# A decoder layer with 64 experts: a half-height matmul in place of a zero-padded one, and the final sum through SBUF

## The chip, the cores and the metric

The kernel runs on one core of a Trainium2 chip. The metric is the device time of one execution in microseconds, as the median of the runs shown. The core has a matrix engine (TensorE, PE), three engines for elementwise work (VectorE or DVE, ScalarE or ACT, GpSimd or POOL), a queue engine (SyncE, SP) that issues most transfers, and 16 DMA engines that move data between the chip's memory (DRAM) and the on-chip SBUF. TensorE has its weights loaded by a separate instruction (PEld in the profile) ahead of each matmul, and accumulates in PSUM.

## The reference

One pre-norm decoder layer on 4 x 512 tokens of 512 features, all in float32:

```python
x = x + self_attention(layernorm(x))            # 16 heads, window of 128, rope, W_out and a bias
x = x + cross_attention(layernorm(x), context)  # 32 heads, rms-normed q and k
x = x + moe(layernorm(x))
# moe: 64 experts, the best 8 for each token, capacity 256 tokens for an expert
h = silu(xe @ gate_proj) * (xe @ up_proj)       # [256, 512] @ [512, 192]
ye = h @ down_proj                              # [256, 192] @ [192, 512]
out[token] += ye * weight                       # scattered back and summed over the 8 experts
```

## The kernel before

The kernel runs four stages, one after the other, each a block that all engines enter and leave together: self-attention, cross-attention, routing (`route`) and the experts (`experts`). The change lies in `experts` alone.

The expert loop takes one expert after the other. For expert e, GpSimd gathers its 256 token rows by two indirect transfers (L1499), TensorE transposes them (`turn`, L1659), and `up` multiplies them by the gate and up weights, 36 matmuls of 256 columns. ScalarE and VectorE form silu(gate) * up, and `down` multiplies that by the down weights. Two GpSimd transfers (L1510) then add the weighted rows into DRAM: those of even experts into `out`, which holds the layer's residual, those of odd experts into a second array, `odd_sum`. At the end `out += odd_sum` has to be done: 2048 rows of 512 floats, 4 MB each.

Every product is made of three float32r matmuls, since each operand is split into a high part and the remainder (`hh`/`hl` for the inner activations, `dh`/`dl` for the down weights). The helper `product` (L72 to L74) issues high by high, low by high and high by low. The inner size of an expert is 192 = 128 + 64. The first 128 rows go through `product`. For the last 64 rows (R = 64) the array's height of 128 is used twice over by L1681: `hh` holds the high activations in both halves, `dh` the high weights in rows 0 to 63 and their remainder in rows 64 to 127, so that one matmul gives two of the three terms. L1682 gives the third, `hl` by `dh`: it too takes all 128 rows, and rows 64 to 127 of `hl` are zero. A memset of GpSimd (L1515) zeroes them once, ahead of the first gather, and TensorE waits for it (`s_zero`, L1685) before its first transpose.

So `down` issues for each half j of the tokens five matmuls of 512 columns, L72, L73, L74, L1681, L1682, twice for an expert. On TensorE the order for step e is `up(e)`, `turn(e+1)`, `down(e-1)`. Weights come in by SP in a ring of four buffers (`raw`, `rawd`), issued when VectorE is done with the buffer.

The final sum is GpSimd's: it waits for all scattered adds (`st_y`), and issues four transfers from DRAM to DRAM that add as they go (L1528), 1 MB each, and waits for them. When all engines are at the end of a block, SP clears the semaphores of the stage (L66), one instruction each.

Of the kernel before, what the change touches and what calls it, by code (L numbers as in the profile page):

```python
# [5 lines left out]
F32 = mybir.dt.float32  # L6
# [4 lines left out]
ALU = mybir.AluOpType  # L11
# [3 lines left out]
P = 128  # L15
B, S, D = 4, 512, 512
T = S // P
NT = B * T
# [3 lines left out]
E, I, TOPK = 64, 192, 8  # L22
CAP = 256
CT = CAP // P
# [1387 lines left out]
def experts(nc, ident, token, target, xn3, weights_of, odd_sum, out):  # L1412

    R = I - P
    RING, DL = weights_of.AHEAD, 2
    PIECES = 4
    out_pieces, odd_pieces = [a.rearrange("(i n) d -> i n d", i=PIECES) for a in (out, odd_sum)]
    with ExitStack() as ctx:
        m = Phase(nc, ctx, "ex")
        raw, rawd, ld_w, ld_d = weights_of.raw, weights_of.rawd, weights_of.ld_w, weights_of.ld_d  # L1420
# [9 lines left out]
        hh = m.sb("hh", [P, 2, 2, CAP], F32R)  # L1430
        hl = m.sb("hl", [P, 2, 2, CAP], F32R)
        y = m.sb("y", [P, RING, CT, D])
        bx = [m.ps(f"bx{i}", [P, C, P]) for i in range(2)]
        ba = [m.ps(f"ba{i}", [P, 2, CAP]) for i in range(2)]
        bb = [m.ps(f"bb{i}", [P, CAP]) for i in range(2)]
# [1 line left out]

        ld_g = [m.sem(f"ld_g{k}") for k in range(RING)]
        st_y = [m.sem(f"st_y{k}") for k in range(RING)]
        st_out, s_zero = m.sem("st_out"), m.sem("zero")  # L1440
        counters = []

        def counter(name):
# [19 lines left out]
        def loop(eng, first, step, last):  # L1463

            first()
            for e in range(RING + 1):
                step(e, e % RING, e // RING)
            with eng.Fori(1, ROUNDS) as r:
                for k in range(1, RING + 1):
                    step(RING * r + k, k % RING, r + k // RING)  # L1470
            for e in range(RING * ROUNDS + 1, E):
                step(e, e % RING, e // RING)
            last()
# [6 lines left out]
        @block.sync  # L1480
        def _(sp):
            def step(e, k, r):
                if not isinstance(e, int) or e < E - RING:
                    wait(sp, s_wl, 2 * e + 2)
                    weights_of.load_gate_up(sp, e + RING, k)
                    wait(sp, s_dl, DL * e + DL)
                    weights_of.load_down(sp, e + RING, k)

            loop(sp, lambda: None, step, lambda: None)

        @block.gpsimd
        def _(pool):
            def gather(e):
                if e >= RING:
                    pool.wait_ge(s_yA, START + e - RING + 1)
                    pool.wait_ge(s_yD, START + e - RING + 1)
                for j in range(CT):
                    at = CT * e + j
                    pool.indirect_dma_start(out=xg[:, e % RING, j, :], out_offset=None, in_=xn3,  # L1499
                                            in_offset=bass.IndirectOffsetOnAxis(token[:, at:at + 1], 0))\  # L1500
                        .then_inc(ld_g[e % RING], 16)

            def add(e):
                pool.wait_ge(s_yA, START + e + 1)
                pool.wait_ge(s_yD, START + e + 1)
                if e > 1:
                    pool.wait_ge(st_y[(e - 2) % RING], 16 * CT * ((e - 2) // RING + 1))
                for j in range(CT):
                    at = CT * e + j
                    pool.indirect_dma_start(out=odd_sum if e % 2 else out, out_offset=bass.IndirectOffsetOnAxis(target[:, at:at + 1], 0),  # L1510
                                            in_=y[:, e % RING, j, :], in_offset=None, bounds_check=NT * P - 1,
                                            oob_is_err=False, compute_op=ALU.add)\
                        .then_inc(st_y[e % RING], 16)

            pool.memset(hl[R:2 * R, :, 1].bitcast(F32), 0.0).then_inc(s_zero, 1)  # L1515
            gather(0)
            gather(1)
            for e in range(E):
                if e + 2 < E:
                    gather(e + 2)  # L1520
                if e >= 2:
                    add(e - 2)
            add(E - 2)
            add(E - 1)
            for k in range(RING):
                pool.wait_ge(st_y[k], 16 * CT * E // RING)
            for i in range(PIECES):
                pool.dma_start(out_pieces[i], odd_pieces[i], accum_op=ALU.add, max_dma_last_dim=8192).then_inc(st_out, 16)  # L1528
            pool.wait_ge(st_out, 16 * PIECES)

        def weight_parts(i, k):

# [62 lines left out]
        @block.vector  # L1595
        def _(dve):
            def weights(e, i, k):
                dve.wait_ge(s_wh, START + 2 * e + 2)
                for src, hi, lo in weight_parts(i, k):
                    dve.tensor_tensor(lo, src, hi.bitcast(F32), ALU.subtract).then_inc(s_wl, 1)  # L1600

            def down_weights(e, i, k):
                dve.wait_ge(s_dh, START + 2 * e + 1)
                dve.tensor_tensor(dl[:, i], rawd[:, k, 0], dh[:, i, 0].bitcast(F32), ALU.subtract).then_inc(s_dl, 1)
                dve.wait_ge(s_dh, START + 2 * e + 2)
                dve.tensor_tensor(dh[R:2 * R, i, 1], rawd[0:R, k, 1], dh[0:R, i, 1].bitcast(F32),
                                  ALU.subtract).then_inc(s_dl, 1)

            def tokens(e, i):
                for j in range(CT):  # L1610
                    dve.wait_ge(s_xh, START + CT * e + j + 1)
                    at = slice(j * P, (j + 1) * P)
                    dve.tensor_tensor(xl[:, i, :, at], bx[j][:], xh[:, i, :, at].bitcast(F32), ALU.subtract).then_inc(s_xl, 1)  # L1613

            def inner(e, i):
                dve.wait_ge(s_sg, START + 2 * e + 2)
                dve.tensor_tensor(h[:, i, 0], ba[i][:, 1], sg[:, i, 0], ALU.mult).then_inc(s_h, 1)
                dve.tensor_tensor(h[0:R, i, 1], bb[i][R:2 * R], sg[0:R, i, 1], ALU.mult).then_inc(s_h, 1)

            def inner_low(e, i):  # L1620
                dve.wait_ge(s_hh, START + 3 * e + 2)
                dve.tensor_tensor(hl[:, i, 0], h[:, i, 0], hh[:, i, 0].bitcast(F32), ALU.subtract).then_inc(s_hl, 1)
                dve.tensor_tensor(hl[0:R, i, 1], h[0:R, i, 1], hh[0:R, i, 1].bitcast(F32), ALU.subtract).then_inc(s_hl, 1)

            def store(e, k, r):
                dve.wait_ge(s_dn, START + 2 * e + 2)
                if not isinstance(e, int) or e >= RING:
                    dve.wait_ge(st_y[k], 16 * CT * r)
                dve.tensor_scalar(y[:, k, 1], by[1][:], xg[:, k, 1, gate_of(e)], None, ALU.mult).then_inc(s_yD, 1)

            def first():
                weights(0, 0, 0)
                tokens(0, 0)
                down_weights(0, 0, 0)

            def step(e, k, r):
                ahead = not isinstance(e, int) or e < E - 1
                i = k % 2
                if ahead:
                    weights(e + 1, 1 - i, (k + 1) % RING)  # L1640
                inner(e, i)
                if ahead:
                    tokens(e + 1, 1 - i)
                inner_low(e, i)
                if not isinstance(e, int) or e > 0:
                    store(e - 1, (k - 1) % RING, r - (k == 0))
                if ahead:
                    down_weights(e + 1, 1 - i, (k + 1) % RING)

            loop(dve, first, step, lambda: store(E - 1, (E - 1) % RING, (E - 1) // RING))  # L1650

        @block.tensor
        def _(pe):
# [17 lines left out]
            def down(e, i):  # L1671
                pe.wait_ge(s_dl, START + 2 * e + 2)
                pe.wait_ge(s_hh, START + 3 * e + 3)
                pe.wait_ge(s_hl, START + 2 * e + 2)
                for j in range(CT):
                    wait(pe, (s_yA, s_yD)[j], e)
                    at = slice(j * P, (j + 1) * P)
                    product(pe, by[j][:], lambda c: hh[:, i, 0, at], lambda c: hl[:, i, 0, at], lambda c: dh[:, i, 0],
                            lambda c: dl[:, i], 1, stop=False)

                    pe.matmul(by[j][:], hh[:, i, 1, at], dh[:, i, 1], start=False, stop=False)  # L1681
                    pe.matmul(by[j][:], hl[:, i, 1, at], dh[:, i, 1], start=False, stop=True).then_inc(s_dn, 1)  # L1682

            def first():
                pe.wait_ge(s_zero, 1)  # L1685
                turn(0, 0, 0)

            def step(e, k, r):
# [91 lines left out]
```

## Time and profile before

| | us |
|---|---|
| median of 3 runs | 1782.93 (1781.84 to 1784.24) |
| the profiled execution | 1782.93 |
| its span, first to last instruction | 1781.1 |
| TensorE busy, of the span | 1478.7 (83%) |
| VectorE busy | 1109.2 (62%) |
| ScalarE busy | 1049.9 (59%) |
| GpSimd busy | 610.0 (34%) |
| expert loop, first gather to last matmul | 1239.75 to about 1740 |
| final sum, issue of L1528 to its last landing | 1750.37 to 1773.4 |

The profiled execution took 1782.93 us, 1.8 us more than its span, and is itself the median of the three. A row of a timeline gives a start, a duration, the engine, the line, what is written and read, and the shape. For a matmul the form `128*128` is the height and width of the array that it uses, and `128x512` the rows and columns that stream through. Matmuls are pipelined: where one is recorded with 0.39 us and the next starts 0.23 us later, 0.23 us is what it costs on the engine. The chain of waits gives each step with the time until the next one, and so that cost.

### The profile page before, as it was taken

To read this page: it belongs to the slowest core of one execution; us is meant where nothing else is said; L and a number is where in the kernel's file an instruction comes from. 1 tells how busy PE (TensorE), PEld (TensorE's weight loads), DVE (VectorE), ACT (ScalarE), POOL (GpSimd) and SP (SyncE) were. 2 spreads that over 40 slices of the span, in tenths; PEclk is the share of its full clock that TensorE was granted. 3 is DMA by queue.
4 is the path that set the end of the run, shared out by engine and by line. 5 is a ranking of instruction groups with operands and counts; after the bars stand their busy time and mean duration, and the time that the engine had idled before them with its cause. 6 is when DMAs were issued, how large, how long until landed. Compare 5 with 4: busy or idle time off the path is not lost. (4 is left out here: it accounts for less than half of the span.)

```text
span 1781.1 us, 30293 instructions
## 1 busy us (share of the span) xinstructions
PE 1478.7 (83%) x10066; PEld 1123.2 (63%) x10066; DVE 1109.2 (62%) x2035; ACT 1049.9 (59%) x2046; POOL 610.0 (34%) x436
## 2 busy tenths in 40 slices
PE   3988898988859798798887989435999999999990
PEld 2777676777747426525633842315899999999990
DVE  4667676667636426624813642577788888888880
ACT  3555455555534793694586479003677777777770
POOL 2444343444410000000000000021477777777772
PEclk9999999999979999999989989555899999999995
DMA  5000000000010002002002000421799999999986
GB/s 210 1 19 19 19 19 25 13 25 13 13 53 11 1 1 96 1 1 96 1 1 78 18 1 1 158 110 41 219 298 294 299 298 299 300 295 295 288 189 119
DMA packets 83620, 188.65 MB, mean 106 GB/s; under 512 B 13561, under 2 KB 13817, under 8 KB 83008
## 3 DMA queue, kind: packets, MB, share of 16 engines
q0 software_dynamic: 29248, 72.53, 18.3%
q1 hardware_dynamic: 53696, 113.74, 18.3%
q8 instruction: 71, 1.16, 0.3%
q10 hardware_dynamic: 576, 0.98, 0.2%
q14 instruction: 29, 0.24, 0.0%
HBM read 139.34 MB, written 55.05 MB: 109 GB/s over the span
## 5 line engine op out<-in xcount | busy, mean ns | idle before, releaser
L893 ACT ACTIVATE stage<-xa_ring 128x1024 f32<-128x1024 f32 x256 | 239.0, 1041 | 22.5 <-PE xa_ring L1115 22.5
L273 POOL TENSOR_TENSOR sa_prob<-sa_prob,sa_rinv 128x1024 f32<-128x1024 f32 x64 | 121.2, 1893 | 244.1 <-DVE sa_rinv L436 244.1
L793 POOL TENSOR_TENSOR xa_ve<-xa_mv,xa_eps 128x4 f32<-128x4 f32 x8 | 1.6, 200 | 581.0 <-DVE xa_mv L915 581.0
L1499 POOL DMA_INDIRECT ex_xg<-xn,token x128 | 172.1, 1345 | 82.9 <-issue 63.3
L331 ACT ACTIVATE sa_prob<-sa_sc_ps,sa_nmax 128x256 f32<-128x256 f32 x256 | 117.8, 473 | 110.9 <-DVE sa_nmax L423 110.9
L1127 PE MATMUL xa_out<-stage,xa_v 128*17 128x512 f32 x1024 | 139.7, 617 | 21.7 <-ACT stage L893 13.2
L72 PE MATMUL ex_ba<-ex_xh,ex_wh 128*128 128x256 f32 x512 | 150.6, 294 | 3.7 <-DVE ex_xl L1613 3.7
L74 PE MATMUL ex_ba<-ex_xh,ex_wl 128*128 128x256 f32 x512 | 145.8, 285 | 0.0
L73 PE MATMUL ex_ba<-ex_xl,ex_wh 128*128 128x256 f32 x512 | 145.7, 285 | 0.0
L1600 DVE TENSOR_TENSOR ex_wl<-ew_raw,ex_wh 128x1024 fp32r<-128x1024 f32 (+1 forms) x128 | 116.9, 955 | 35.9 <-ACT ex_wh L1543 35.9
L1031 DVE COPY xa_oT<-xa_out 128x512 f32<-128x512 f32 x32 | 22.1, 692 | 164.5 <-PE xa_out L1127 164.5
L423 DVE TENSOR_REDUCE sa_nmax<-sa_sc_ps 128x2 f32<-128x512 f32 x128 | 83.0, 687 | 65.7 <-PE sa_sc_ps L568 65.7
L1510 POOL DMA_INDIRECT out_dram<-ex_y,target x64 | 103.0, 1609 | 23.1 <-issue 23.1
L72 PEld LDWEIGHTS ex_ba<-ex_xh,ex_wh 128*128 128x128 f32 x512 | 98.6, 193 | 19.4 <-issue 19.4
L1510 POOL DMA_INDIRECT odd_sum<-ex_y,target x64 | 102.8, 1606 | 22.5 <-issue 18.9
L1543 ACT ACTIVATE ex_wh<-ew_raw 128x1024 fp32r<-128x1024 f32 (+1 forms) x128 | 100.2, 831 | 7.8 <-PEq L1450 7.8
L1104 PE MATMUL xa_ring<-ident,xa_stack 128*128 128x128 f32 x512 | 75.7, 290 | 32.8 <-DVE xa_stack L966 11.9
L1115 PE MATMUL xa_ring<-xa_qT,xa_kT 64*128 64x512 f32 x512 | 97.8, 461 | 5.6 <-DVE xa_qT L974 2.9
L1115 PEld LDWEIGHTS xa_ring<-xa_qT,xa_kT 64*128 64x128 f32 x512 | 40.2, 192 | 97.1 <-issue 92.7
L73 PEld LDWEIGHTS ex_ba<-ex_xl,ex_wh 128*128 128x128 f32 x512 | 99.0, 193 | 0.0
L74 PEld LDWEIGHTS ex_ba<-ex_xh,ex_wl 128*128 128x128 f32 x512 | 98.9, 193 | 0.0
L1104 PEld LDWEIGHTS xa_ring<-ident,xa_stack 128*128 128x128 f32 x512 | 61.4, 149 | 51.7 <-issue 25.2
(222 smaller groups left out, 4295.1 us busy)
## 6 DMA issues: line engine op xcount, KB each, us to landing
ew_raw<-in_L_ffn_gate_proj_dram SPq DMA_DIRECT2D x64, 384.0 KB, 5.7
ew_raw<-in_L_ffn_up_proj_dram SPq DMA_DIRECT2D x64, 384.0 KB, 7.6
ew_rawd<-in_L_ffn_down_proj_dram SPq DMA_DIRECT2D x64, 256.0 KB, 5.1
ew_rawd<-in_L_ffn_down_proj_dram SPq DMA_DIRECT2D x64, 128.0 KB, 6.5
sa_x<-in_x_dram SPq DMA_DIRECT2D x16, 256.0 KB, 2.7
x<-sa_x SPq DMA_DIRECT2D x16, 256.0 KB, 2.0
stage<-in_ctx_dram SPq DMA_DIRECT2D x16, 256.0 KB, 3.4
stage<-x SPq DMA_DIRECT2D x16, 256.0 KB, 4.4
```

Source lines behind the costliest of these rows:

```text
L72: pe.matmul(out, hi_l(c), hi_r(c), start=(c == 0), stop=False)
L73: pe.matmul(out, hi_l(c), lo_r(c), start=False, stop=False)
L74: last = pe.matmul(out, lo_l(c), hi_r(c), start=False, stop=(stop and c == chunks - 1))
L273: pool.tensor_tensor(prob[:, 4 * g:4 * g + 4, :], prob[:, 4 * g:4 * g + 4, :], rinv[:, 4 * g:4 * g + 4].unsqueeze(2).to_broadcast([P, 4, 2 ...
L331: act.activation(prob[:, h, :], sc_ps[p][:, i, :], ACT.Exp, bias=nmax[:, h:h + 1], accum_out=rsum[:, h:h + 1]).then_inc(s_ex[p], 1)
L893: act.activation(prob[:, u // 2 % 2, 2 * (u % 2):2 * (u % 2) + 2, :], ring[u % 3][:], ACT.Exp, scale=D2 ** -0.5).then_inc(s_ex[u % 3], 1)
L1104: last = pe.transpose(turn_banks[q % 2][:, a, :], stack[:, 2 * (4 * q + a):2 * (4 * q + a) + 2, :].bitcast(F32) .rearrange("p h w -> p (h ...
L1115: last = pe.matmul(ring[u % 3][:, i, :], kT[half, pair, kt * P:(kt + 1) * P], qT[half, pair, :], start=True, stop=True)
L1127: last = pe.matmul(out_ps[32 * i:32 * i + D2 + 1, :], v[:, kt, 4 * g + i, :], prob[:, w % 2, i, :], start=(kt == 0), stop=(kt == T - 1))
L1499: pool.indirect_dma_start(out=xg[:, e % RING, j, :], out_offset=None, in_=xn3, in_offset=bass.IndirectOffsetOnAxis(token[:, at:at + 1], 0))\
L1510: pool.indirect_dma_start(out=odd_sum if e % 2 else out, out_offset=bass.IndirectOffsetOnAxis(target[:, at:at + 1], 0), in_=y[:, e % RING, ...
L1600: dve.tensor_tensor(lo, src, hi.bitcast(F32), ALU.subtract).then_inc(s_wl, 1)
```

## The change

It has two parts. In the first the matmul L1682 takes rows 0 to 63 alone, of `hl` and of `dh`; so the zeroes are needed no more, and the memset, its semaphore and TensorE's wait for it go. In the second the final sum moves from GpSimd to SP and VectorE. SP waits for the scattered adds, loads `out` in four pieces of 1 MB into a new SBUF buffer (`even`) and `odd_sum` in four pieces into the weight buffers, which are free by then. VectorE adds each piece when both its loads have landed, and SP stores it to `out`. The partition p holds rows 16p to 16p + 15, and a piece is 4 of these rows, 8 KB in one run. Seven more semaphores are made, and so cleared, than before.

```diff
@@ experts
-    out_pieces, odd_pieces = [a.rearrange("(i n) d -> i n d", i=PIECES) for a in (out, odd_sum)]
+    out_pieces, odd_pieces = [a.rearrange("(p i n) d -> p i (n d)", p=P, i=PIECES) for a in (out, odd_sum)]
...
+        even = m.sb("even", [P, PIECES, NT // PIECES * D])
+        piece = NT // PIECES * D
+        odd = [flat[:, i * piece:(i + 1) * piece] for flat in (
+            rawd[:].rearrange("p k c d -> p (k c d)"), raw[:].rearrange("p k n c f -> p (k n c f)")) for i in range(2)]
...
-        st_out, s_zero = m.sem("st_out"), m.sem("zero")
+        ld_sum = [m.sem(f"ld_sum{i}") for i in range(PIECES)]
+        s_sum = [m.sem(f"sum{i}") for i in range(PIECES)]
+        st_out = m.sem("st_out")
@@ sync (SP)
-            loop(sp, lambda: None, step, lambda: None)
+            def last():
+                for k in range(RING):
+                    sp.wait_ge(st_y[k], 16 * CT * E // RING)
+                for i in range(PIECES):
+                    sp.dma_start(even[:, i], out_pieces[:, i]).then_inc(ld_sum[i], 16)
+                    sp.dma_start(odd[i], odd_pieces[:, i]).then_inc(ld_sum[i], 16)
+                for i in range(PIECES):
+                    sp.wait_ge(s_sum[i], 1)
+                    sp.dma_start(out_pieces[:, i], even[:, i]).then_inc(st_out, 16)
+                sp.wait_ge(st_out, 16 * PIECES)
+
+            loop(sp, lambda: None, step, last)
@@ gpsimd (POOL)
-            pool.memset(hl[R:2 * R, :, 1].bitcast(F32), 0.0).then_inc(s_zero, 1)
             gather(0)
...
-            for k in range(RING):
-                pool.wait_ge(st_y[k], 16 * CT * E // RING)
-            for i in range(PIECES):
-                pool.dma_start(out_pieces[i], odd_pieces[i], accum_op=ALU.add, max_dma_last_dim=8192).then_inc(st_out, 16)
-            pool.wait_ge(st_out, 16 * PIECES)
@@ vector (DVE)
-            loop(dve, first, step, lambda: store(E - 1, (E - 1) % RING, (E - 1) // RING))
+            def last():
+                store(E - 1, (E - 1) % RING, (E - 1) // RING)
+                for i in range(PIECES):
+                    dve.wait_ge(ld_sum[i], 32)
+                    dve.tensor_tensor(even[:, i], even[:, i], odd[i], ALU.add).then_inc(s_sum[i], 1)
+
+            loop(dve, first, step, last)
@@ tensor (PE), down
-                    pe.matmul(by[j][:], hl[:, i, 1, at], dh[:, i, 1], start=False, stop=True).then_inc(s_dn, 1)
+                    pe.matmul(by[j][:], hl[0:R, i, 1, at], dh[0:R, i, 1], start=False, stop=True).then_inc(s_dn, 1)
@@ tensor (PE), first
-                pe.wait_ge(s_zero, 1)
```

On TensorE the end of `down` for one expert and the start of `up` for the next stand like this before (`ex_by` is the PSUM tile of the down product, `ex_ba` that of the gate and up product; the last column is the shape written):

```order
L1681 MATMUL ex_by<-ex_dh,ex_hh 128x512
L1682 MATMUL ex_by<-ex_dh,ex_hl 128x512
L72 MATMUL ex_by<-ex_dh,ex_hh 128x512
L73 MATMUL ex_by<-ex_dl,ex_hh 128x512
L74 MATMUL ex_by<-ex_dh,ex_hl 128x512
L1681 MATMUL ex_by<-ex_dh,ex_hh 128x512
L1682 MATMUL ex_by<-ex_dh,ex_hl 128x512
L72 MATMUL ex_ba<-ex_xh,ex_wh 128x256
```

And now, where L1698 and L1699 are the lines that were L1681 and L1682:

```order
L1698 MATMUL ex_by<-ex_dh,ex_hh 128x512
L1699 MATMUL ex_by<-ex_dh,ex_hl 128x512
L72 MATMUL ex_by<-ex_dh,ex_hh 128x512
L73 MATMUL ex_by<-ex_dl,ex_hh 128x512
L74 MATMUL ex_by<-ex_dh,ex_hl 128x512
L1698 MATMUL ex_by<-ex_dh,ex_hh 128x512
L1699 MATMUL ex_by<-ex_dh,ex_hl 128x512
L72 MATMUL ex_ba<-ex_xh,ex_wh 128x256
```

Nothing has moved: as many matmuls in the same order, with the same shape written. What differs does not stand in these rows, since it is the number of rows that L1699 reads: the array height that it is given is 64, and that of all its neighbours 128. The same goes for all 64 experts.

On SP the end of the expert stage before, from its last load of weights (L66 is the clearing of semaphores):

```order
L1211 DMA ew_rawd<-in_L_ffn_down_proj_dram 64x512
L1418 UNCONDITIONAL_BRANCH
L63 UNCONDITIONAL_BRANCH
L66 ISA x25
L62 UNCONDITIONAL_BRANCH
L63 UNCONDITIONAL_BRANCH
L66 ISA x8
```

And now:

```order
L1499 DMA ex_even<-out_dram 128x2048
L1500 DMA ew_rawd<-odd_sum 128x2048
L1499 DMA ex_even<-out_dram 128x2048
L1500 DMA ew_rawd<-odd_sum 128x2048
L1499 DMA ex_even<-out_dram 128x2048
L1500 DMA ew_raw<-odd_sum 128x2048
L1499 DMA ex_even<-out_dram 128x2048
L1500 DMA ew_raw<-odd_sum 128x2048
L1503 DMA out_dram<-ex_even 128x2048 x4
L1418 UNCONDITIONAL_BRANCH
L63 UNCONDITIONAL_BRANCH
L66 ISA x32
```

Eight loads, then four stores, came in behind the last load of weights, and the stage clears 32 semaphores in place of 25. GpSimd's four transfers L1528, which stood behind its last scattered adds, are gone; four additions of VectorE (L1665) stand behind its last L1629.

## Rows read from the trace of the kernel before

**Rows 1.** Page: the span of the profiled execution.
```profile
span 1781.1 us, 30293 instructions
```

**Rows 2.** Windows of the expert loop: busy us by engine, clock, DMA share, GB/s.
```profile
1500.00:1700.00 200.00, 200.00 (x1424) 184.31 (x1424) 174.17 (x293) 157.37 (x320) 156.70 (x106) 1.00 1.05 295
```

**Rows 3.** Chain of waits, one expert turn: start us, us, what.
```profile
1378.15 0.87 PE ex_bx L1659 x8
...
1381.09 0.23 PE ex_by L1682
1381.32 0.21 PE ex_ba L72
1381.52 0.12 PE ex_ba L73
...
1385.72 0.87 PE ex_bx L1659 x8
```

**Rows 4.** Line L1682: duration ns min/median/max, first and last start us, form.
```profile
L1682 PE MATMUL ex_by<-ex_dh,ex_hl x128: 387/388/398, 1266.3 to 1739.6; 128*128 128x512 f32 x128
```

**Rows 5.** TensorE timeline, full then 32-column tiles: start us, us, what.
```profile
117.91 0.40 PE L74 MATMUL sa_pr_ps<-sa_wh,sa_xl 128*128 128x512 f32 x1
118.23 0.32 PE L552 MATMUL sa_out_ps<-sa_pT,sa_v 128*32 128x128 f32 x4
```

**Rows 6.** Timeline of TensorE, full tiles (L1135) then 64-row tiles (L1115).
```profile
621.75 0.33 PE L1135 MATMUL xa_b<-ident,xa_oT 128*128 128x128 f32 x1
...
621.92 0.49 PE L1135 MATMUL xa_b<-ident,xa_oT 128*128 128x128 f32 x3
...
622.13 0.27 PE L1135 MATMUL xa_b<-ident,xa_oT 128*128 128x128 f32 x1
622.34 0.51 PE L1115 MATMUL xa_ring<-xa_qT,xa_kT 64*128 64x512 f32 x2
```

**Rows 7.** Chain of waits at the end; landings of line L1528.
```profile
1744.13 5.62 DMA odd_sum<-ex_y,target
...
1750.37 3.46 POOL out_dram L1528 x4
...
DMA to landing us min/median/max: 8.3/14.7/21.3
```

**Rows 8.** Lines L1418 (end of a block) and L66: count, ns min/median/max, starts.
```profile
L1418 POOLq DRAIN  x1: 5037/5037/5037, 1773.5 to 1773.5; - x1
...
L66 SPq EVENT_SEMAPHORE_RANGE_CLEAR  x171: 25/30/49, 23.9 to 1780.8; - x171
```

**Rows 9.** Windows: two other stages, the final sum.
```profile
8.00:28.00 20.00, 0.73 (x4) 0.71 (x4) 13.44 (x13) 10.64 (x5) 1.68 (x4) 1.00 1.01 387
1160.00:1168.00 8.00, 6.41 (x23) 2.48 (x20) 3.42 (x11) 0.00 (x0) 0.00 (x0) 0.78 1.05 408
1753.00:1773.00 20.00, 0.00 (x0) 0.00 (x0) 0.00 (x0) 0.00 (x0) 0.83 (x1) 0.50 0.98 203
```

**Rows 10.** SyncE timeline and windows in the routing stage.
```profile
1142.00 0.34 SPq L1274 DMA_DIRECT2D ro_consts<-consts_dram  x1
...
1142.00:1144.00 2.00, 0.00 (x0) 0.00 (x0) 1.96 (x16) 0.00 (x0) 0.67 (x2) 0.50 0.43 81
...
1170.00:1172.00 2.00, 0.00 (x0) 0.00 (x0) 1.97 (x2) 0.00 (x0) 0.99 (x1) 0.59 0.06 24
```

**Rows 11.** Line L1279 (4 MB store) and line L167 (VectorE, 2048 columns).
```profile
L1279 SPq DMA_DIRECT2D odd_sum<-ro_zero x1: 586/586/586, 1151.1 to 1151.1; - x1
...
DMA to landing us min/median/max: 20.2/20.2/20.2
...
L167 DVE TENSOR_TENSOR sa_ol<-sw_raw_out,sa_oh x1: 2292/2292/2292, 21.3 to 21.3; 128x2048 fp32r<-128x2048 f32 x1
```

**Rows 12.** Timeline of GpSimd at the start of the expert stage.
```profile
1238.87 0.52 POOL L1515 MEMSET ex_hl<- 64x512 f32 x1 [56.97 <-POOLq L1450]
1239.75 1.24 POOL L1499 DMA_INDIRECT ex_xg<-xn,token  x1 [0.36 <-issue]
```

## The prediction

> **What bounds the kernel now.** I read the page first, for the span of 1781.1 us [rows 1]; the profiled execution took 1782.93 us, which is also the median of the three runs, so a change of the span goes to the time as it is. Then the windows over the expert loop: from 1500 to 1700 us TensorE is busy for 200.00 of 200 us, at full clock, VectorE for 174, ScalarE for 157, GpSimd for 157 [rows 2]. Nothing but TensorE bounds the loop there, and it has no gap in which new work of its own could hide. The chain of waits confirms it: all its steps in the loop are TensorE's, and one turn, from the transposes of one expert to those of the next, takes 1385.72 - 1378.15 = 7.57 us [rows 3]. In it a matmul of 512 columns costs 0.23 us and one of 256 columns 0.12 us. The other place is the end: the chain goes from the last scattered add (landed at 1744.13 + 5.62 = 1749.75) to the four adding transfers, the first issued at 1750.37, the last landing 21.3 us after its issue [rows 7], and then nothing but the end of the block up to 1781.1. So there are two things to price: what the half-height matmul does to a full TensorE, 128 times, and the end.
>
> **The half-height matmul.** It saves no time by its size: a matmul costs its columns (0.23 us for 512, 0.12 for 256 [rows 3]), and the 512 stay. What is new is its neighbours. L1682 was 128 rows high like all around it [rows 4]; now it is a 64-row tile between full ones, in each expert twice, so the array changes shape four times for an expert. The trace of before has such changes elsewhere. In self-attention a full matmul of 512 columns started at 117.91, and the next, in 32-column tiles, at 118.23 [rows 5]: 0.32 us in place of 0.23, so 0.09 us more. In cross-attention full transposes start 0.11 us apart (of the three from 621.92 the last one is at 622.13), but the first 64-row matmul after them starts at 622.34, 0.21 us on: 0.10 us more [rows 6]. And the first matmul in a new shape is longer as well, as its weights are not loaded beside the matmul before it: the transpose behind a change is recorded with 0.33 us against 0.27, and the next one starts 0.17 us later in place of 0.11, so 0.06 us more [rows 6]; the pair of 64-row matmuls that loads two tiles' weights at once shows 0.51 us, against the 0.388 us of L1682 [rows 4, 6].
>
> The array-shape rule stands in the Trainium skill, TensorEngine Tiling (Array Packing), section Key Properties: changing the tiling mode, not just the tile, drains the engine. The 0.09 and 0.10 us of the rows above agree with it: by that rule all four changes of an expert cost, and none of them is free.
>
> The sum for one expert: four changes at 0.095 us (the mean of 0.09 and 0.10) are 0.38 us. Of the four weight loads that now stand bare, the one ahead of `up` was bare before: its first matmul L72 costs 0.21 us where its followers cost 0.12 [rows 3]. Three are new, at 0.055 us: 0.165 us. Together 0.545 us for an expert, times 64 is 34.9 us, all of it on the chain, since TensorE is never idle there. No other engine gets later: they wait for TensorE, and a turn of 8.1 us gives them and the transfers more room.
>
> Bounds. From below: one 64-row matmul alone between full ones, on the same rows as they use, does not stand in the trace, and could be taken at nothing, like any other matmul: 0. With the changes of shape alone it is 4 x 64 x 0.09 = 23 us. From above: 0.10 for the change and 0.12 for the load (0.51 - 0.39), four times for 64 experts, 56 us. I take 34.9, by the nearest rows: a full matmul of 512 columns for the change, a single full tile for the load.
>
> **The final sum.** Before, from the landing at 1749.75 [rows 7] to the last landing, just before GpSimd's next instruction at 1773.5 [rows 8] and so near 1773.4, it took 23.6 us; the transfers ran at a DMA share of 0.98 and 203 GB/s, counted once for the 4.19 MB added [rows 9]. Now 8.39 MB are loaded and 4.19 MB stored by the same 16 engines. Loads of SP ran at 387 GB/s between 8 and 28 us, and the store of zeros at 408 GB/s, each with a DMA share over 1 [rows 9], so the engines were full and the two kinds add: 8.39/0.387 = 21.7 us and 4.19/0.408 = 10.3 us. To that comes the way from the wait to the first bytes: SP issued at 1142.00, and the window 1142 to 1144 has a share of 0.43, so bytes moved for the last 0.9 us of it [rows 10]: 1.2 us with the wait. And the way from the last bytes to the landing: the 4 MB store was issued at 1151.1 and landed 20.2 us later, at 1171.3, while the window 1170 to 1172 has a share of 0.06, so its bytes ended near 1170.1 [rows 10, 11]: 1.1 us. The additions of VectorE take 2.3 us each (128x2048 in 2.292 us [rows 11]). None is on the way: all eight loads are queued before the first store, so the first three stores (7.7 us) run behind the last load, while the fourth piece is added. If that cover were gone, 2.3 us would show. The new waits hold up nothing else: SP's last load of weights and VectorE's last L1629 stand ahead of them. The end of the sum: 1749.75 + 1.2 + 21.7 + 10.3 + 1.1 = 1784.05, 10.7 us later than now.
>
> **Behind the sum.** From the last landing to the end of the span it was 7.7 us, and 5.04 of them are one instruction: GpSimd's DRAIN at the end of the block, which starts at 1773.5, when its wait for the transfers is over [rows 8]. Now GpSimd has nothing to wait for there and comes to its DRAIN once its last scattered add is issued, soon after 1744.13 [rows 7], so it lies beside the sum of 34 us: 5.0 us less. Seven more semaphores are cleared by SP, at 30 ns each [rows 8] 0.2 us. Net -4.8. If the DRAIN is not spent there but stays at the end, these 5.0 us are lost again.
>
> **The start.** The memset of 0.52 us stood ahead of the first gather, which began at 1239.75 [rows 12], and with that gather the chain of the stage begins. Without it the gather starts at least 0.5 us earlier: -0.5. TensorE's wait for the zeroes costs nothing, since it waits for the gather anyway. The new semaphores have no start value to be set.
>
> **The sum:** +34.9 + 10.7 - 4.8 - 0.5 = +40.3 us. 1782.93 + 40.3 = 1823 us.
>
> **The rivals.**
> *A change of shape costs more* (0.22 us, all four): 1782.9 + 56 + 5.4 = 1844 us. For it speaks the 0.51 us of the 64-row pair; against it, that this pair loads two tiles.
> *It costs nothing here*, as both shapes begin at row 0 and the same accumulation goes on: 1782.9 + 5.4 = 1788 us, and the whole loss is in the sum. Against it speak both changes that rows show; for it only that none of them is this one.
> *The transfers of the sum go slowly.* Reads of 8 KB at a step of 32 KB in DRAM are not in the trace. At the 203 GB/s of the adding transfers, 12.58 MB take 62 us in place of 32: 1853 us.
> *Faster.* A 64-row tile leaves half of the array free: in cross-attention two such matmuls are recorded within one entry of 0.51 us [rows 6], so they run side by side. If L1682 ran beside its neighbour, 128 matmuls at 0.23 us would go, 29 us: 1782.9 - 29.4 + 5.4 = 1759 us. It would decide where the matmul after L1682 starts less than 0.2 us behind it. Against it: the neighbour needs all 128 rows, so also those that L1682 holds.
>
> **How the numbers follow.** The forecast 0.64, dearer changes 0.15, free changes 0.09, slow transfers 0.08, side by side 0.04. The forecast's own range is 1806 to 1840: 23 us for the changes alone at the low end, 51 (0.2 us each) at the high end, and for the sum between the peak of loads and some 300 GB/s. The range to hold 8 times in 10 leaves out the free and the side-by-side cases and most of the slow transfers: 1805 to 1846 us. About 0.2% or 3.6 us is what a measurement can tell from no change. Faster has the 0.04 of its case; a free change with a quicker sum could come within 0.2%: 0.03; slower 0.93.
>
> **What would show it.** In the chain of waits of the changed kernel one turn should take 8.1 us in place of 7.57, with the steps after L1698 and after L1699 longer, and the steps between L72, L73 and L74 as before. L1699's form should read 64*128, and its mean be near 0.44 us. The eight loads should move at about 390 GB/s, the last store land near 34 us after the last scattered add, and GpSimd's DRAIN start some 2 us after its last scattered add is issued, with the span's end some 3 us behind the last landing. I am wrong if the turn stays at 7.57 us, if the DRAIN is still last, or if the sum takes twice as long.

## The result

The changed kernel takes 1835.59 us (median, 1833.61 to 1843.49) against 1783.59 us before (1781.84 to 1789.80). The ratio is 1.0297, with a 95% interval of 1.0263 to 1.0331: 52 us slower. Forecast were 1823 us and slower, with 1805 to 1846 us as the range. The sign and the two causes of the loss in the loop (changes of shape and bare weight loads) came as forecast; the loss was 52 us where 40 were forecast, as one term was mis-sized.

The profiled execution of the changed kernel took 1835.34 us. Its page gives the span and the busy times:

```profile
span 1833.4 us, 30310 instructions
...
PE 1529.5 (83%) x10066; PEld 1120.1 (61%) x10066; DVE 1123.8 (61%) x2039; ACT 1057.9 (58%) x2046; POOL 608.8 (33%) x431
```

The span is 52.3 us longer than in [rows 1]. Three differences of start times make it up, each read in both traces:

| stretch | before | changed | difference |
|---|---|---|---|
| start of the span to the first gather | 1239.75 | 1242.23 | +2.5 |
| first gather to the issue of the last scattered add | 504.4 | 549.5 | +45.1 |
| from there to the end of the span | 37.0 | 41.6 | +4.7 |

The first is no part of the change: the stages before the experts are the same code, and over the ten traces of this study the first gather starts anywhere from 1237.9 to 1254.8 us. The other two are the change's two parts, 49.8 us together, inside the ratio's interval of 47 to 59 us.

**The loop.** Windows of the changed kernel, one over the loop and two over the final sum (busy us of PE, PEld, DVE, ACT, POOL, then clock, DMA share, GB/s):

```profile
1500.00:1700.00 200.00, 200.00 (x1303) 166.29 (x1301) 160.63 (x266) 146.10 (x291) 143.03 (x97) 1.00 1.01 271
1802.50:1820.00 17.50, 0.00 (x0) 0.00 (x0) 6.88 (x3) 0.00 (x0) 0.00 (x0) 0.50 1.01 408
1820.00:1829.00 9.00, 0.00 (x0) 0.00 (x0) 2.29 (x1) 0.00 (x0) 0.00 (x0) 0.50 1.01 428
```

TensorE is recorded busy for 200.00 us of 200 as in [rows 2], but with 1303 matmuls in place of 1424: each costs more. A busy engine can be a slowed one. The transfers fell to 271 GB/s, since each expert's are spread over a longer turn. In the chain of waits the transposes of two experts stand at

```profile
1424.79 0.87 PE ex_bx L1676 x8
...
1433.08 0.87 PE ex_bx L1676 x8
```

so a turn takes 8.29 us against 7.57 in [rows 3]: 0.73 us more, 62 or 63 times, is 45 us. Where in the turn it sits, the timeline of TensorE shows (start, duration, line, form):

```profile
1434.48 0.40 PE L1698 MATMUL ex_by<-ex_dh,ex_hh 128*128 128x512 f32 x1
1434.80 0.50 PE L1699 MATMUL ex_by<-ex_dh,ex_hl 64*128 64x512 f32 x1
1435.23 0.50 PE L72 MATMUL ex_by<-ex_dh,ex_hh 128*128 128x512 f32 x1
1435.57 0.40 PE L73 MATMUL ex_by<-ex_dl,ex_hh 128*128 128x512 f32 x1
1435.81 0.39 PE L74 MATMUL ex_by<-ex_dh,ex_hl 128*128 128x512 f32 x1
1436.04 0.40 PE L1698 MATMUL ex_by<-ex_dh,ex_hh 128*128 128x512 f32 x1
1436.36 0.50 PE L1699 MATMUL ex_by<-ex_dh,ex_hl 64*128 64x512 f32 x1
1436.79 0.39 PE L72 MATMUL ex_ba<-ex_xh,ex_wh 128*128 128x256 f32 x1
1437.02 0.28 PE L73 MATMUL ex_ba<-ex_xl,ex_wh 128*128 128x256 f32 x1
```

From L1698 to L1699 it is 0.32 us in place of 0.23, from L1699 to L72 0.43, from that L72 to L73 0.34, and from L73 to L74 0.24, as ever. Again from L1698 to L1699 0.32, from L1699 to the first L72 of `up` 0.43, and from that to L73 0.23. Before, this last step took 0.19 us:

```profile
1698.97 0.35 PE L72 MATMUL ex_ba<-ex_xh,ex_wh 128*128 128x256 f32 x1
1699.16 0.28 PE L73 MATMUL ex_ba<-ex_xl,ex_wh 128*128 128x256 f32 x1
```

The excesses of one turn are 0.09 + 0.20 + 0.11 + 0.09 + 0.20 + 0.04 = 0.73 us, the whole difference. L1699 itself is recorded with 0.50 us, where [rows 4] had 0.388, and its form is 64*128:

```profile
L1699 PE MATMUL ex_by<-ex_dh,ex_hl x128: 492/500/502, 1269.0 to 1787.7; 64*128 64x512 f32 x128
```

The timeline of the weight loads (PEld) shows where the time goes:

```profile
1434.25 0.19 PEld L1698 LDWEIGHTS ex_by<-ex_dh,ex_hh 128*128 128x128 f32 x1
1434.80 0.18 PEld L1699 LDWEIGHTS ex_by<-ex_dh,ex_hl 64*128 64x128 f32 x1 [0.36 <-issue]
1435.23 0.19 PEld L72 LDWEIGHTS ex_by<-ex_dh,ex_hh 128*128 128x128 f32 x1 [0.25 <-issue]
1435.34 0.19 PEld L73 LDWEIGHTS ex_by<-ex_dl,ex_hh 128*128 128x128 f32 x1
```

Between full tiles a load starts with the matmul ahead of it: the load for L1698 at 1434.25, 0.23 us before L1698 itself. L1699's load starts at 1434.80, together with L1699, and L72's at 1435.23, together with L72. The time before each of the two loads fits an engine that first runs empty; the load itself then stands in the open, with no matmul beside it. Behind them L73's load, in an unchanged shape, is ahead again.

**The end.** The chain of waits (start, us, what):

```profile
1791.76 5.75 DMA odd_sum<-ex_y,target
1797.58 0.34 SPq L1499
...
1801.12 19.28 DMA ew_raw<-odd_sum
1820.42 2.29 DVE ex_even L1665
```

and the stores of SP, their landings, and the end of the block:

```profile
1807.30 15.77 SPq L1503 DMA_DIRECT2D out_dram<-ex_even  x4
...
DMA to landing us min/median/max: 7.5/11.8/15.6
...
L1418 POOLq DRAIN  x1: 9748/9748/9748, 1790.1 to 1790.1; - x1
...
L1418 SPq COMPARE_BRANCH  x1: 38/38/38, 1830.2 to 1830.2; - x1
```

The last add lands at 1797.51, the eight loads are issued from 1797.58, the last piece is added at 1820.42, and SP's wait for the stores ends at 1830.2: 32.7 us, against 23.6 before. The bytes flow at 408 and 428 GB/s in the windows above. GpSimd's DRAIN is recorded from 1790.1, 1.7 us ahead of the issue of the last add, and is over 9.7 us later, long before the sum is; from the last landing to the end of the span it is 3.2 us, where it was 7.7.

### The profile page after: what moved, and what is told of

Same layout as the page of the kernel before. It is cut to its first block and busy times, and to the rows that moved or that the text cites. A ratio compares the mean times of both kernels' runs of the same rounds, so it can differ in the third digit from the quotient of the medians.

```text
span 1833.4 us, 30310 instructions
## 1 busy us (share of the span) xinstructions
PE 1529.5 (83%) x10066; PEld 1120.1 (61%) x10066; DVE 1123.8 (61%) x2039; ACT 1057.9 (58%) x2046; POOL 608.8 (33%) x431
## 5 line engine op out<-in xcount | busy, mean ns | idle before, releaser
L72 PE MATMUL ex_ba<-ex_xh,ex_wh 128*128 128x256 f32 x512 | 152.9, 299 | 3.7 <-DVE ex_xl L1624 3.7
L74 PE MATMUL ex_ba<-ex_xh,ex_wl 128*128 128x256 f32 x512 | 145.9, 285 | 0.0
L73 PE MATMUL ex_ba<-ex_xl,ex_wh 128*128 128x256 f32 x512 | 145.5, 284 | 0.0
L1527 POOL DMA_INDIRECT odd_sum<-ex_y,target x64 | 102.7, 1605 | 23.6 <-issue 19.2
L72 PEld LDWEIGHTS ex_ba<-ex_xh,ex_wh 128*128 128x128 f32 x512 | 98.5, 192 | 19.7 <-issue 19.7
L1115 PE MATMUL xa_ring<-xa_qT,xa_kT 64*128 64x512 f32 x512 | 98.3, 463 | 5.6 <-DVE xa_qT L974 2.9
L1115 PEld LDWEIGHTS xa_ring<-xa_qT,xa_kT 64*128 64x128 f32 x512 | 40.4, 193 | 98.2 <-issue 93.8
L73 PEld LDWEIGHTS ex_ba<-ex_xl,ex_wh 128*128 128x128 f32 x512 | 99.3, 194 | 0.0
L74 PEld LDWEIGHTS ex_ba<-ex_xh,ex_wl 128*128 128x128 f32 x512 | 98.9, 193 | 0.0
L1569 ACT ACTIVATE ex_sg<-ex_ba 128x256 f32<-128x256 f32 x64 | 24.6, 385 | 122.2 <-PE ex_bb L74 122.2
```

The lines of the kernel that those rows point to most:

```text
L72: pe.matmul(out, hi_l(c), hi_r(c), start=(c == 0), stop=False)
L73: pe.matmul(out, hi_l(c), lo_r(c), start=False, stop=False)
L74: last = pe.matmul(out, lo_l(c), hi_r(c), start=False, stop=(stop and c == chunks - 1))
L1115: last = pe.matmul(ring[u % 3][:, i, :], kT[half, pair, kt * P:(kt + 1) * P], qT[half, pair, :], start=True, stop=True)
```

## Experiments

Timed ratios are against the kernel before, run beside them; turns (the mean over the loop) and stretches are read in each run's trace. The edits of e1, e3, e4, e7, e5 and e10 stand in the kernel before. All expectations were written with the changed kernel's trace at hand.

| run | edit | ratio (95%) | turn, us | last add's issue to the end, us |
|---|---|---|---|---|
| before | | 1 | 7.57 | 37.0 |
| changed | both parts | 1.0297 (1.0263 to 1.0331) | 8.29 | 41.6 |
| e1_half_only | half-height matmul alone | 1.0275 (1.0243 to 1.0307) | 8.29 | 36.8 |
| e2_sum_only | sum through SBUF alone | 1.0027 (1.0009 to 1.0045) | 7.57 | 41.4 |
| e3_rows96 | L1682 over 96 rows | 1.0003 (0.9985 to 1.0022) | 7.57 | 36.3 |
| e4_half_grouped | half height, the two of an expert together | 1.0106 (1.0073 to 1.0140) | 7.87 | 37.0 |
| e7_full_grouped | the same order, full height | 1.0015 (0.9996 to 1.0033) | 7.57 | 37.3 |
| e5_wait_on_sp | SP waits for the adding transfers | 0.9995 (0.9973 to 1.0017) | 7.56 | 34.2 |
| e10_wait_on_sp_2 | the same again | 0.9995 (0.9980 to 1.0011) | 7.57 | 34.1 |
| e9_even_early | e2, with `out` loaded earlier | 1.0022 (1.0004 to 1.0040) | 7.56 | 40.8 |

**One part at a time.** e1 is the kernel before with this edit, and without the memset and the wait for it:

```diff
-                    pe.matmul(by[j][:], hl[:, i, 1, at], dh[:, i, 1], start=False, stop=True).then_inc(s_dn, 1)
+                    pe.matmul(by[j][:], hl[0:R, i, 1, at], dh[0:R, i, 1], start=False, stop=True).then_inc(s_dn, 1)
```

> The kernel before with the half-height matmul alone (no zeroes, no memset); the final sum stays with the adding transfers. Theory, now that the changed kernel's chain shows 0.43 us behind each half-height matmul: an expert's turn has four changes of shape at about 0.10 us and three bare weight loads at about 0.10 us, 0.71 us for an expert, so +45 us on before, and about 8.28 us for a turn in place of 7.57. The forecast's own prices (bare load 0.055 us) would give +35 us. Rival: the half-height matmul costs nothing by itself and the loop is slower since the buffers moved in SBUF or the weights' transfers changed with the new sum: then this kernel is as fast as before.

Measured: 1832.09 us beside 1785.28 us for before, 47 us slower by the medians, 43 to 55 by the ratio's interval. In its chain of waits the transposes stand at

```profile
1435.47 0.87 PE ex_bx L1658 x8
...
1443.76 0.87 PE ex_bx L1658 x8
```

8.29 us apart, so the whole loss of the loop is this edit's. The forecast's price for the bare load, 8.1 us for a turn, does not fit, and the rival is out: the buffers and the weight transfers are here as before.

e2 is the changed kernel with the full-height matmul, the memset and its wait put back:

```diff
+            pool.memset(hl[R:2 * R, :, 1].bitcast(F32), 0.0).then_inc(s_zero, 1)
...
-                    pe.matmul(by[j][:], hl[0:R, i, 1, at], dh[0:R, i, 1], start=False, stop=True).then_inc(s_dn, 1)
+                    pe.matmul(by[j][:], hl[:, i, 1, at], dh[:, i, 1], start=False, stop=True).then_inc(s_dn, 1)
```

> The kernel before with the final sum through SBUF alone; the matmul L1682 keeps its 128 rows and the zeroes. Theory: the end from the last scattered add's landing to the end of the span takes 36 us in place of 31.4, so +4.5 us, and the turn stays at 7.57 us. Rival: the loss of the loop belongs to the sum part (its 32 KB buffer, or the queue it takes): then most of the 52 us is here.

Measured: +0.27%, 1.6 to 8 us by the interval, with a turn of 7.57 us and an end 4.5 us longer. The two parts add up to the whole: 2.75% and 0.27% for 2.97%.

**Is it the height, or the shape?**

```diff
-                    pe.matmul(by[j][:], hl[:, i, 1, at], dh[:, i, 1], start=False, stop=True).then_inc(s_dn, 1)
+                    pe.matmul(by[j][:], hl[0:96, i, 1, at], dh[0:96, i, 1], start=False, stop=True).then_inc(s_dn, 1)
```

> The kernel before with L1682 over 96 rows in place of 128 (rows 64 to 95 are the zeroes), 128 times. Theory: the price is for the change of the array's shape, and 96 rows are still given the full array (form 96*128), so the time is that of before within 0.2%. Rival: reading fewer rows than the neighbours is what costs, whatever the shape: then +20 to +45 us as with 64 rows.

Measured: no difference. Line L1682 in its trace, load and matmul, and the transposes in its chain:

```profile
L1682 PEld LDWEIGHTS ex_by<-ex_dh,ex_hl x128: 187/188/188, 1269.0 to 1742.3; 96*128 96x128 f32 x128
L1682 PE MATMUL ex_by<-ex_dh,ex_hl x128: 391/392/396, 1269.2 to 1742.5; 96*128 96x512 f32 x128
...
1434.05 0.87 PE ex_bx L1659 x8
...
1441.61 0.87 PE ex_bx L1659 x8
```

The 128 matmuls take 96 rows and last 0.392 us, against 0.388 in [rows 4], and the turn is 7.56 us. Taking 96 rows between neighbours of 128 costs nothing, so it is not the smaller number of rows as such that costs. The form reads 96*128 and not 128*128, so the row does not show that these matmuls are given the array in its full height, as the theory has it; what is shown is that no step around them is longer.

**How often does the shape change?** In e4 the half-height matmuls of both halves stand behind one another:

```diff
                 for j in range(CT):
...
                     pe.matmul(by[j][:], hh[:, i, 1, at], dh[:, i, 1], start=False, stop=False)
-                    pe.matmul(by[j][:], hl[0:R, i, 1, at], dh[0:R, i, 1], start=False, stop=True).then_inc(s_dn, 1)
+                for j in range(CT):
+                    at = slice(j * P, (j + 1) * P)
+                    pe.matmul(by[j][:], hl[0:R, i, 1, at], dh[0:R, i, 1], start=False, stop=True).then_inc(s_dn, 1)
```

> The half-height matmul alone, as in e1, but the two of an expert stand behind one another at the end of the down step, so the shape changes twice for an expert in place of four times. Theory: two changes at 0.10 us and one bare load at 0.10 us (the other, ahead of the up step, was bare before), 0.3 us for an expert: +20 us on before. If each half-height matmul costs by itself (0.35 us each, whatever stands beside it), it is +45 us as in e1.

Measured: +1.06%, 19 us, and 7.87 us for a turn. Its timeline of TensorE around the two, and the transposes and the pair in its chain:

```profile
1435.21 0.39 PE L1679 MATMUL ex_by<-ex_dh,ex_hh 128*128 128x512 f32 x1
1435.53 0.73 PE L1682 MATMUL ex_by<-ex_dh,ex_hl 64*128 64x512 f32 x2
1436.19 0.39 PE L72 MATMUL ex_ba<-ex_xh,ex_wh 128*128 128x256 f32 x1
1436.41 0.28 PE L73 MATMUL ex_ba<-ex_xl,ex_wh 128*128 128x256 f32 x1
...
1432.89 0.87 PE ex_bx L1658 x8
...
1435.60 0.66 PE ex_by L1682 x2
...
1440.76 0.87 PE ex_bx L1658 x8
```

From L1679, the full one, to the first L1682 it is 0.32 us. From there to L72 it is 0.66 us. The entry of the pair lasts 0.73 us, and the 128 matmuls of the line are recorded with 0.39 to 0.50 us. Taking the 0.39 for the second of a pair, since it stands behind its like, and the 0.50 for the first, as L1699 has it, the second starts some 0.34 us behind the first, and L72 some 0.32 behind the second. So a change of shape costs 0.09 us above 0.23 each time, and the first matmul in a new shape some 0.10 us above 0.23, though the one behind it has the same tile: that is the bare load. And L72 to L73 is 0.22 us, where it was 0.19 before. For the expert: 2 x 0.09 + 0.10 + 0.03 = 0.31 us, and the turn is longer by 0.30. The loss goes with the number of changes and not with the number of half-height matmuls, which is the same as in e1.

The control for the order alone, with 128 rows in the lines above:

> The control of e4: the two matmuls L1682 of an expert stand behind one another at the end of the down step, but over 128 rows as before. Theory: without a change of shape the order costs nothing, and the time is that of before within 0.2%; then the 20 us of e4 are its two changes of shape and its bare load. Rival: the new order delays the product of the first half, and ScalarE and GpSimd with it: some us slower.

Measured: 1.0015 (0.9996 to 1.0033), which does not exclude up to 6 us more, but its turn is that of before to 0.01 us,

```profile
1430.92 0.87 PE ex_bx L1659 x8
...
1438.50 0.87 PE ex_bx L1659 x8
```

and first gather to last add's issue takes 504.2 us (504.4 before). The order costs nothing in the loop.

**The DRAIN of GpSimd.** A part of the forecast was that this wait goes for free once GpSimd has nothing to wait for. It can be had without the sum through SBUF:

```diff
-            pool.wait_ge(st_out, 16 * PIECES)
...
-            loop(sp, lambda: None, step, lambda: None)
+            loop(sp, lambda: None, step, lambda: sp.wait_ge(st_out, 16 * PIECES))
```

> The kernel before, full-height matmuls and the adding transfers of GpSimd, with one edit: SP waits for their landing in place of GpSimd, so that GpSimd comes to its DRAIN right after it has issued them. Theory: the DRAIN of 5.0 us, which now follows the last landing, runs beside the transfers of 20 us, and the time falls by 4 to 5 us (ratio 0.9975). Rival: the DRAIN ends only after the last of GpSimd's own transfers has landed, and then takes its 5 us all the same: no change.

> The kernel of e5 once more, since its trace had the end 2.7 us shorter than before (28.6 us from the landing of the last scattered add to the end of the span, against 31.4) while its timed ratio, 0.9995 with 0.9973 to 1.0017, could not tell this from nothing. Theory: the shorter end is in every execution, so the trace shows 28.6 us again and the ratio lies near 0.9985. Rival: it was chance of one execution, and this trace shows some 31 us.

Neither timing tells it from before. Their traces agree with one another, e5 first, then e10 (span; issue of the last scattered add and the time to its landing; the DRAIN at the block's end; the end of SP's wait for the transfers):

```profile
span 1784.0 us, 30293 instructions
...
1749.76 5.58 DMA odd_sum<-ex_y,target
...
L1418 POOLq DRAIN  x1: 24264/24264/24264, 1757.2 to 1757.2; - x1
...
L1418 SPq COMPARE_BRANCH  x1: 38/38/38, 1779.0 to 1779.0; - x1
```

```profile
span 1776.4 us, 30293 instructions
...
1742.26 5.79 DMA odd_sum<-ex_y,target
...
L1418 POOLq DRAIN  x1: 23962/23962/23962, 1749.9 to 1749.9; - x1
...
L1418 SPq COMPARE_BRANCH  x1: 38/38/38, 1771.4 to 1771.4; - x1
```

From the last add's issue to the end it is 34.2 and 34.1 us, where the five traces that have GpSimd wait for the transfers show 36.3 to 37.3. The DRAIN is recorded from 1757.2, beside the issues of the four transfers, and lasts 24 us: it did not vanish, it ends some 2.4 us after the last transfer's landing (1757.2 + 24.3 = 1781.5 against 1779.0 in e5, 1773.9 against 1771.4 in e10). So in e5 neither the theory nor the rival held as it was put: the gain in the trace is about 2.7 us, half of the 5, as the DRAIN waits for GpSimd's own transfers and then takes 2.4 us in place of 5.0. In e10 the trace bore out the theory, with 28.4 us from the landing of the last add to the end, where e5 had 28.7 and before 31.4. In time the gain is not shown: 2.7 us are 0.15%, inside both intervals, as is no gain at all.

**Filling the time of the last adds.** To e2's kernel this edit is made:

```diff
-                for k in range(RING):
+                for k in (0, 2):
                     sp.wait_ge(st_y[k], 16 * CT * E // RING)
                 for i in range(PIECES):
                     sp.dma_start(even[:, i], out_pieces[:, i]).then_inc(ld_sum[i], 16)
+                for k in (1, 3):
+                    sp.wait_ge(st_y[k], 16 * CT * E // RING)
+                for i in range(PIECES):
                     sp.dma_start(odd[i], odd_pieces[:, i]).then_inc(ld_sum[i], 16)
```

> The sum through SBUF as in e2, full-height matmuls, but the four loads of out are issued as soon as the adds of the even experts have landed, and only the loads of odd_sum wait for the last adds. Theory: the DMA engines start on 4 MB some 4 us earlier and fill the time of the last scattered adds, so the end is 3 to 4 us shorter than in e2: +1 us on before. Rival: these loads delay the scattered adds by as much as they gain, and it is as e2, +4.5 us.

Measured: 1.0022, as e2. In its trace (landing of the last add; the four early loads; two windows):

```profile
1742.14 10.44 DMA odd_sum<-ex_y,target
...
1743.55 1.93 SPq L1499 DMA_DIRECT2D ex_even<-out_dram  x4
...
1742.00:1748.00 6.00, 0.00 (x0) 0.00 (x0) 0.00 (x0) 0.00 (x0) 1.56 (x1) 0.50 1.01 163
1748.00:1752.50 4.50, 0.00 (x0) 0.00 (x0) 0.00 (x0) 0.00 (x0) 0.00 (x0) 0.50 1.00 358
```

The early loads were issued from 1743.55, between the last add's issue at 1742.14 and its landing, which took 10.44 us in place of the 5.62 of [rows 7]. The engines were full in both windows, at 163 and 358 GB/s. What the loads gained they took from the scattered add: 40.8 us to the end against 41.4, and the ratio is e2's. The rival held.

## Why the prediction came out as it did

*TensorE alone bounds the loop, and nothing hides new work.* Right: still 200.00 of 200 us, and 0.73 us more for each turn came out in full.

*Four changes of shape for an expert, 0.095 us each.* Right in cause and size. e3 shows that it is not the smaller number of rows as such, e4 that the loss goes by the number of changes, and the steps of 0.32 us in place of 0.23 give 0.09 each.

*A bare weight load, 0.055 us, three for an expert.* This term was mis-sized. It measured 0.10 us: some 0.34 us from the first matmul in a new shape to the next, in the changed kernel and in e4, against 0.23. I had read it off transposes, 0.17 against 0.11 us [rows 6]. Those carry 128 columns, which by an estimate stream for some 0.055 us (half of the 0.11 us by which 512 columns cost more than 256 [rows 3]). Their usual 0.11 us is twice that, so by this estimate it already holds a part of a load that the stream does not cover, and the difference shows only the rest; no run tests this reading. Three loads at 0.10 and four changes at 0.09 are 0.66 us. Another 0.04 us lies in the load ahead of `up`, which was priced at nothing as it was bare before: from L72 to L73 it is now 0.23 us, where it was 0.19. The remaining 0.03 us of the 0.73 is in the rounding, as the steps behind L1699 show 0.20 us for a change and a load. Two of the signs named in advance missed with the same term: the step from L72 to L73 in `down` was to stay as before and grew from 0.23 to 0.34 us, since one of the three loads stands there, and L1699 is recorded with 0.50 us and not near 0.44. The higher bound, 0.22 us for each change, was the pair of 64-row tiles: with 0.73/4 = 0.18 us the truth lay between.

The Trainium skill, TensorE: Matmul & The Clock Gate, section Step-by-step: what each phase is for, says that weight loads are pulled ahead of matmuls in flight where the row groups do not conflict or the load goes to the background buffer. The trace agrees for full tiles and shows the limit: the load at 1434.25 is ahead by a whole matmul, and those at 1434.80 and 1435.23, behind a change of shape, not at all.

*The final sum: 34.3 us from landing to landing.* Measured 32.7, as the engines moved 408 and 428 GB/s in place of the 387 taken for loads and the 408 for stores. The additions were covered as said: the last store was issued at about 1822.7 and landed 7.5 us later, behind the others.

*Behind the sum: 5.0 us less from the DRAIN, 0.2 us more for semaphores.* Measured 3.2 us in place of 7.7, so -4.5 against -4.8. The DRAIN was covered, though it lasted 9.7 us and not 5.0: it ended 2.3 us after the last scattered add had landed. The prediction did not foresee that it waits for GpSimd's transfers; it cost nothing here, as those land early.

*The start: -0.5 us for the memset.* It brought nothing. From the start of route's last VectorE step to the first gather it is 4.91 us before (1234.84 to 1239.75) and 4.87 now (1237.36 to 1242.23):

```profile
1242.23 1.20 POOL L1516 DMA_INDIRECT ex_xg<-xn,token  x1 [57.84 <-issue]
```

Without the memset the gather starts as late, so it was not the memset that it waited for; what it was, in the 0.36 us between the two [rows 12] or before, the traces do not show.

*Together.* Of the forecast +40.3 us the loop had 34.9 and measured 45.1, the end had 5.9 and measured 4.7, and the start had -0.5 and measured nothing. The spans differ by 2.5 us more, by chance, since the stages before the experts took that much longer in this execution.

The rivals: free changes are out by e1, side by side by the 0.43 us from L1699 to L72, slow transfers by the 408 GB/s. The dearer change, 0.22 us, was the nearest.

What stays open is how large the gain of e5 is in time: the stages ahead of the experts vary by more than that.

## What to carry to other kernels

Before a matmul of 64 rows is put between full ones on a bound TensorE, count how often the array changes its shape. Here, at full clock, each change costs some 0.09 us, and the weight load behind it another 0.10 us where it was hidden before; zero rows that fill the tile cost nothing, nor do 96 rows. Where the small tile is needed, put all its matmuls behind one another. And the price of an exposed step is read off a neighbour in which it is wholly hidden, not off one in which it is partly paid already.

## What the runs showed of the hardware that was not expected

GpSimd's DRAIN at the end of a block lasts 5.04 us when its transfers have all landed before it starts (before, e1, e3, e4, e7), and when it starts earlier it ends about 2.4 us after the last of them has landed (e5: 24.3 us long, e9: 15.0 us, changed: 9.7 us). Loads queued by SP beside a scattered add in flight lengthen its way from 5.6 to 10.4 us (e9).
